# Reversed context rows from selection products in place of 46 row transfers, pads and mask pieces rearranged

**Trace summary.** How to read it: one execution, slowest core, us unless ns; L and a number is a source line. 1 busy time by engine, 2 the same in 40 slices (tenths; PEclk the granted TensorE clock), 3 DMA queues, 4 the chain that set the end, 5 groups by cost and what they waited for, 6 DMA issues and landing times.

```text
span 415.7 us, 10810 instructions
## 1 busy us (share of the span) xinstructions
PE 328.3 (79%) x2684; PEld 252.8 (61%) x2685; DVE 308.2 (74%) x1293; ACT 219.8 (53%) x587; POOL 156.2 (38%) x185
## 2 busy tenths in 40 slices
PE   4891019997026487989899997999999999999973
PEld 3680019997012353455545556999999999996442
DVE  3863789999992188788979523777777777875787
ACT  3574035323910177686871114666666666661990
POOL 3000701000000002777776750566666667665000
PEclk9996556555555697999999998999999999999998
DMA  8701247998512000223225984456565545538994
GB/s 257 213 11 31 62 141 212 287 250 198 122 50 55 17 2 27 97 104 109 103 103 179 215 293 124 136 179 171 162 170 156 147 141 177 143 117 292 424 345 152
DMA packets 50101, 64.19 MB, mean 154 GB/s; under 512 B 11406, under 2 KB 41868, under 8 KB 49039
## 3 DMA queue, kind: packets, MB, share of 16 engines
q1 hardware_dynamic: 42975, 46.82, 39.1%
q0 software_dynamic: 6864, 16.86, 11.7%
q10 hardware_dynamic: 224, 0.06, 0.1%
HBM read 35.39 MB, written 30.28 MB: 158 GB/s over the span
## 4 chain that ended last, share of the span: by engine, by line
PE 42%; DVE 24%; SPq 12%; ACT 7%; DMA 7%; issue 5%; POOL 2%; ACTq 1%; DVEq 0%; POOLq 0%
PE psT L1246 8%; PE psC L1246 8%; PE psT L1256 8%; PE psT L1142 8%; SPq L480 6%; PE psD L1236 4%; ACT back L937 3%; SPq L535 2%; DVE R L1434 2%; DMA back<-results 2%; DMA mask_skew<-mask 2%; DVE V L1509 2%; POOL slot_rows L697 2%; DVE F L1432 2%; DVE M L1440 1%
## 5 line engine op out<-in xcount | busy, mean ns | idle before, releaser
L697 POOL DMA_INDIRECT slot_rows<-stage,slot x64 | 62.2, 972 | 31.9 <-issue 16.5
L1142 PE MATMUL psT<-x2T,sw 128*128 128x512 f32 x128 | 58.0, 594 | 0.5 <-DVE silu L1540 0.5
L706 POOL DMA_INDIRECT results<-ys_near,idx x40 | 39.4, 985 | 36.6 <-issue 21.7
L1256 PE MATMUL psT<-w,hgT 128*128 x158 | 47.2, 382 | 0.6 <-DVE ys_far L1724 0.6
L706 POOL DMA_INDIRECT results<-ys_far,idx x39 | 38.4, 984 | 20.9 <-issue 15.9
L1246 PE MATMUL psT<-xsT,w_now 128*128 128x128 f32 x320 | 43.1, 279 | 0.0
L916 ACT ACTIVATE w_now<-w 128x256 f32 x79 | 32.9, 417 | 15.7 <-issue 13.5
L1246 PE MATMUL psC<-xsT,w_now 128*128 128x128 f32 x312 | 41.2, 275 | 0.0
L1731 DVE COPY w_now<-w 128x256 f32 x79 | 25.8, 327 | 19.6 <-issue 9.2
L1246 PEld LDWEIGHTS psT<-xsT,w_now 128*128 128x128 f32 x320 | 39.9, 196 | 0.1
L1142 PEld LDWEIGHTS psT<-x2T,sw 128*128 128x128 f32 x128 | 23.1, 190 | 24.6 <-issue 22.0
(11 more groups left out here) (289 smaller groups left out, 727.8 us busy)
## 6 DMA issues: line engine op xcount, KB each, us to landing
xs<-slot_rows SPq DMA_DIRECT2D x79, 129.0 KB, 2.2
back<-results SPq DMA_DIRECT2D x8, 1024.0 KB, 12.1
slot_rows<-fill SPq DMA_DIRECT2D x32, 129.0 KB, 4.7
xk<-in_x SPq DMA_DIRECT2D x4, 1024.0 KB, 10.2
out<-xk SPq DMA_DIRECT2D x7, 512.0 KB, 6.4
w<-in_L_ffn_We SPq DMA_DIRECT2D x1, 2048.0 KB, 12.4
b<-in_L_ffn_be SPq DMA_DIRECT2D x1, 2048.0 KB, 12.7
slot_rows<-stage,slot POOLq DMA_INDIRECT x64
```

The source lines that it names most:

```text
L697: pool.indirect_dma_start(out=slot_rows, out_offset=bass.IndirectOffsetOnAxis(ap=slot[:, w, T:T + 1], axis=0), in_=stage[:, T, :], in_offs ...
L706: pool.indirect_dma_start(out=results, out_offset=bass.IndirectOffsetOnAxis(ap=idx[:, u:u + 1], axis=0), in_=ys(u), in_offset=None, bounds ...
L1142: mm = pe.matmul(psT[m][w][:, :, :].rearrange("p a b -> p (a b)"), (sw1, sw3)[w][:, c, m * P:(m + 1) * P], x2T[:, g, c, :], start=(c == 0) ...
L1256: pe.matmul(psY[c % 2], hgT[:, (c - 2) % 4, :], w2f[:, bass.ds(e, D)], start=True, stop=True).then_inc(y_done, 1)
```

**Timings so far.**

- median of 3 runs: 416.08 us (415.12 to 416.7)
- the profiled execution's own time: 417.44 us
- its span, first to last instruction: 415.7 us
- mean granted TensorE clock: 0.858 of full
- PE busy: 328.3 us (79%)
- DVE busy: 308.2 us (74%)
- ACT busy: 219.8 us (53%)
- POOL busy: 156.2 us (38%)

**Task.**

```
x: (4, 1024, 256)   ctx_1024: (4, 77, 256)
a = layernorm(x)
D = pairwise_euclidean(ctx, a)            # per batch 77 x 1024
R = dtw_cost(D)                           # r = d + min(up, left, diag), row after row
path = backtrack(R)                       # from the last cell to the first
expanded[j] += ctx[i]  for (i, j) on path # 1024 x 256
x = x + expanded
xf = layernorm(x)
gate: softmax, best 2 of 4 groups, best 2 of 16 experts
y = sum over the two experts of weight * ((silu(xf We1 + be1) * (xf We3 + be3)) We2 + be2)
z = (silu(xf ws1 + bs1) * (xf ws3 + bs3)) ws2 + bs2
out = x + y + z
```

**Change tried.** The 47 transfers of `ctx2` are gone. POOL splits `ctx_sb` itself (77 rows) into `ctx_split`, as soon as it has landed, and builds `pick`, a 77 x 110 matrix of zeros and ones. PE multiplies `pick` with `ctx_split` in seven pieces of 468 columns, and ACT copies each product into `ctx_parts`. A product with one 1 in a column copies a bf16 value exactly. `ctx_split` lies on the last rows of `R`, so forward row t = 24 waits for the seven products (its offset divided by a row's bytes, less two). PE multiplies the gate weights with the 77 rows once, and the reversed copy `ctxR` is gone. ACT's list is rearranged around it, and the 32 means of x (L812 before) are spread over the last five turned groups. SP's zero pads now wait only for the last piece of x. The mask goes out in three pieces and comes back in two, the first read with rows 13 to 45.

```diff
-MASK_CUTS = (30, 14, 5, 0)
-MASK_READS = ((14, NT), (5, 14), (0, 5))
+MASK_CUTS = (28, 13, 0)
+MASK_READS = ((13, NT), (0, 13))
...
+PICK = 7
...
+PW = 3 * B * XW // PICK
...
+    split_at = m_at - size([CTX, 3, B, XW], BF16)
+    ctx_split = place("ctx_split", [CTX, 3, B, XW], BF16, at=[split_at])
+    split_row = (split_at - r_at) // (4 * W)
...
-    ctx_sb_at = top[0]
...
-    ctx_rest = place("ctx_rest", [KR, B, D], at=[ctx_sb_at])
-    ctx2 = place("ctx2", [KR, B, D])
+    ctx_rest = place("ctx_rest", [CTX, B, D])
...
-    ctxR = place("ctxR", [P, KC, B, NT], at=[v_at + size([P, CTX, CH], F32)])
-    assert v_at + size([P, CTX, CH], F32) + size([P, KC, B, NT], F32) <= raw_at
+    pick_at = v_at + size([P, CTX, CH], F32)
+    pick = place("pick", [CTX, KR], BF16, at=[pick_at])
+    assert pick_at + size([CTX, KR], BF16) <= raw_at
...
-            sp.dma_start(ctx2[0:BACK, :, :], ctx[:, 0:BACK, :].rearrange("b i d -> i b d")).then_inc(ctx2_loaded, 16)
-            for i in range(NT):
-                sp.dma_start(ctx2[BACK + i:BACK + i + 1, :, :],
-                             ctx[:, CTX - 1 - i:CTX - i, :].rearrange("b i d -> i b d")).then_inc(ctx2_loaded, 16)
-
...
-            pool.wait_ge(ctxT_ready, 2 * KC)
-            flipped = bass.AP(tensor=ctxT, offset=CTX - 1, ap=[[KC * B * CTX, P], [CTX, KC * B], [-1, NT]])
-            pool.tensor_copy(ctxR[:, :, :, :].rearrange("p c b i -> p (c b) i"), flipped).then_inc(ctx_reversed, 1)
-            pool.wait_ge(ctx2_loaded, 16 * (NT + 1))
-            pool.wait_ge(ctx_turned, 1)
-            pool.tensor_copy(ctx_rest[:, :, :], ctx2[:, :, :])
-            pool.tensor_copy(ctx_parts[:, 0, :, 0:D], ctx2[:, :, :]).then_inc(split_step, 1)
+            pool.memset(pick[:, :], 0.0).then_inc(pick_ready, 1)
+            pool.wait_ge(ctx_loaded, 16)
+            pool.tensor_copy(ctx_rest[:, :, :], ctx_sb[:, :, :])
+            pool.tensor_copy(ctx_split[:, 0, :, 0:D], ctx_sb[:, :, :]).then_inc(split_step, 1)
...
-            pool.tensor_tensor(ctx_rest[:, :, :], ctx_rest[:, :, :], ctx_parts[:, 0, :, 0:D],
+            pool.tensor_tensor(ctx_rest[:, :, :], ctx_rest[:, :, :], ctx_split[:, 0, :, 0:D],
...
-            pool.tensor_copy(ctx_parts[:, 1, :, 0:D], ctx_rest[:, :, :]).then_inc(split_step, 1)
+            pool.tensor_copy(ctx_split[:, 1, :, 0:D], ctx_rest[:, :, :]).then_inc(split_step, 1)
...
-            pool.tensor_tensor(ctx_rest[:, :, :], ctx_rest[:, :, :], ctx_parts[:, 1, :, 0:D],
+            pool.tensor_tensor(ctx_rest[:, :, :], ctx_rest[:, :, :], ctx_split[:, 1, :, 0:D],
...
-            pool.tensor_copy(ctx_parts[:, 2, :, 0:D], ctx_rest[:, :, :]).then_inc(split_step, 1)
+            pool.tensor_copy(ctx_split[:, 2, :, 0:D], ctx_rest[:, :, :]).then_inc(split_step, 1)
+
+            pool.wait_ge(pick_ready, 1)
+            for lo, hi, base, step in ((0, BACK, 0, -1), (BACK, KR, 1 - CTX, 1)):
+                pool.affine_select(out=pick[:, lo:hi], in_=pick[:, lo:hi], compare_op=ALU.not_equal, fill=1.0, base=base,
+                                   pattern=[[step, hi - lo]], channel_multiplier=1).then_inc(pick_ready, 1)
...
-            left, whole = ctx_rest[:, :, 0:E + 1], ctx2[:, :, 0:E + 1]
+            left, whole = ctx_rest[:, :, 0:E + 1], ctx_sb[:, :, 0:E + 1]
...
-            pool.tensor_copy(ctx_parts[:, 0, :, D:XW], whole).then_inc(split_step, 1)
+            pool.tensor_copy(ctx_split[:, 0, :, D:XW], whole).then_inc(split_step, 1)
...
-                pool.tensor_tensor(left, left, ctx_parts[:, part, :, D:XW], ALU.subtract).then_inc(split_step, 1)
+                pool.tensor_tensor(left, left, ctx_split[:, part, :, D:XW], ALU.subtract).then_inc(split_step, 1)
...
-                ins = pool.tensor_copy(ctx_parts[:, part + 1, :, D:XW], left)
+                ins = pool.tensor_copy(ctx_split[:, part + 1, :, D:XW], left)
...
+            def mean_rows(lo, hi):
+                for T in range(lo, hi):
+                    if T >= 2:
+                        act.wait_ge(x_mean_step, T - 1)
+                    act.activation(psC[0][:, T % 2 * D:T % 2 * D + D], xk[:, T, 0:D], ACT.Copy, scale=-1.0 / D,
+                                   accum_out=xk[:, T, XM:XW]).then_inc(x_mean_step, 1)
+
...
-                act.activation(ctx_rest[:, b, :], ctx2[:, b, :], ACT.Copy, scale=-1.0 / D,
+                act.activation(ctx_rest[:, b, :], ctx_sb[:, b, :], ACT.Copy, scale=-1.0 / D,
...
+            act.wait_ge(mean_step, B)
+            act.activation(ctx_sb[:, :, E:E + 1], ctx_mean[:, :].unsqueeze(2), ACT.Copy)
+            act.activation(ctx_sb[:, :, 0:E], psQ, ACT.Copy, scale=-0.5).then_inc(ctx_gate_read, 1)
+            turned_rows(0)
...
-            act.wait_ge(mean_step, B)
-            act.activation(ctx2[:, :, E:E + 1], ctx_mean[:, :].unsqueeze(2), ACT.Copy)
-            act.activation(ctx2[:, :, 0:E], psQ, ACT.Copy, scale=-0.5).then_inc(ctx_gate_read, 1)
-            turned_rows(0)
...
+            turned_rows(2)
...
-            for n in range(2, 8):
+            for n in range(PICK):
+                act.wait_ge(ctx_picked, n + 1)
+                act.activation(ctx_parts[:, :, :, :].rearrange("r s b d -> r (s b d)")[:, PW * n:PW * n + PW],
+                               psC[n % 2][0:KR, 0:PW], ACT.Copy).then_inc(picks_copied, 1)
+            act.wait_ge(picks_copied, PICK)
+            for n in range(3, 8):
...
+                mean_rows(6 * (n - 3), 6 * (n - 2))
...
-
-            for T in range(TILES):
-                if T >= 2:
-                    act.wait_ge(x_mean_step, T - 1)
-                act.activation(psC[0][:, T % 2 * D:T % 2 * D + D], xk[:, T, 0:D], ACT.Copy, scale=-1.0 / D,
-                               accum_out=xk[:, T, XM:XW]).then_inc(x_mean_step, 1)
+            mean_rows(30, TILES)
...
-            pe.wait_ge(ctx_reversed, 1)
...
-                    pe.matmul(psQ[0:BACK, b, :], ctxT[:, c, b, 0:BACK], gwT[:, c, :], start=(c == 0), stop=(c == KC - 1))
-                for c in range(KC):
-                    mm = pe.matmul(psQ[BACK:KR, b, :], ctxR[:, c, b, :], gwT[:, c, :],
-                                   start=(c == 0), stop=(c == KC - 1))
+                    mm = pe.matmul(psQ[:, b, :], ctxT[:, c, b, :], gwT[:, c, :], start=(c == 0), stop=(c == KC - 1))
...
+                if n == 2:
+                    pe.wait_ge(parts_ready, 3)
+                    pe.wait_ge(pick_ready, 3)
+                    for k in range(PICK):
+                        if k >= 2:
+                            pe.wait_ge(picks_copied, k - 1)
+                        pe.matmul(psC[k % 2][0:KR, 0:PW], pick[:, :],
+                                  ctx_split[:, :, :, :].rearrange("i s b d -> i (s b d)")[:, PW * k:PW * k + PW],
+                                  start=True, stop=True).then_inc(ctx_picked, 1)
...
-            pe.wait_ge(parts_ready, 3)
+            pe.wait_ge(picks_copied, PICK)
...
+                if t + 2 == split_row:
+                    dve.wait_ge(ctx_picked, PICK)
```

More of the change, by code:

```diff
@@ L130, in build @@
     eps = place("eps", [P, 1])
-    ctx_mean = place("ctx_mean", [KR, B])
+    ctx_mean = place("ctx_mean", [CTX, B])
     low = top[0]
@@ L253, in build @@
     psW = psD[0][:, 0, 0:KC * E].rearrange("p (c e) -> p c e", c=KC)
-    psQ = psC[1][0:KR, 0:B * E].rearrange("i (b e) -> i b e", b=B)
+    psQ = psC[1][0:CTX, 0:B * E].rearrange("i (b e) -> i b e", b=B)
     psL = psD[0][:, :, :].rearrange("p a b -> p (a b)").rearrange("p (t e) -> p t e", e=E)
@@ L312, in build @@
     ctx_loaded = sem("ctx_loaded")
-    ctx2_loaded = sem("ctx2_loaded")
     ramp_ready = sem("ramp_ready")
-    ctx_reversed = sem("ctx_reversed")
+    ctx_picked = sem("ctx_picked")
+    picks_copied = sem("picks_copied")
+    pick_ready = sem("pick_ready")
     cst_ready = sem("cst_ready")
```

**Forecast.** The prediction took late zero pads behind 46 row transfers on SP, POOL slowing the first root, and late mask pieces as the bounds; 6.7 + 4.3 + 6.0 + 0.6 = 17.6 us, from 416.08 to 398.5 us, range 395.0 to 402.5.

**Effect.** New time over old: 0.9613, so faster.

| | before | after |
|---|---|---|
| median of 4 runs, us (lowest to highest) | 415.6 (414.27 to 416.7) | 400.52 (398.83 to 400.74) |
| profiled execution, us | 417.44 | 400.65 |
| its span, us | 415.7 | 398.5 |
| last root ends, us | 60.28 | 49.53 |
| first forward row starts, us | 60.9 | 50.2 |

The changed kernel is faster: ratio 0.9613 [0.9569, 0.9657], 16.1 us of 415.6 by the ratio and 15.1 by the medians. The forecast was 398.5 us in a range of 395.0 to 402.5 us; the measured 400.52 us lies in it, 2.0 us above the forecast. In the profiled executions the span fell by 17.2 us, of which 16.94 us had been gained when PE turned the mask. The part behind it took 0.3 us less.

What follows compares the result with a forecast made beforehand.

Steps and rivals of the forecast that it cites:

- Pads, 6.7 us: Zero pads on SP wait for x alone, so DVE's first root starts at 37.19 instead of 43.89 us: 6.7 us.
- First root without POOL, 4.3 us: DVE's first root, no longer beside POOL's split, takes 2.18 us in place of 6.48: 4.3 us, bounds 0 and 4.5.
- Split moved to 5 us, at nothing: POOL's context split, run from 5.1 to 14.4 us beside DVE's statistics of x, costs nothing.
- The rival that the split slows the statistics: DVE's statistics lose up to 4.5 us beside POOL's split and the whole front moves: 403.0 us; chance 0.05.
- Mask pieces, 6.0 us: New mask pieces let PE turn the mask 6.9 us after the last backward row instead of 13.0; 6.0 us taken.
- PE's clock at the mask, 0.6 us: No idle gap before PE turns the mask, so no granted clock of 0.50 there: 0.6 us, bounds 0 and 1.25.
- ACT's order and the deadlines: Work due at forward rows 8, 20 and 24 all hides, with 1.1, 1.4 and 0.7 us to spare.
- the rival of a new wait: One of three forward-row deadlines is missed; about 400.5 us if PE's clock gain at the mask fails too; chance 0.06.
- if DVE idles on the picks: Sign in the forward rows that would prove the prediction wrong; it expected no DVE idle at rows 8, 20 and 24.
- 65.4 us, 0.7 us before row 24: Forward rows: the seventh pick product needs five copies after the third band at 62.0 us, ready at 65.4 us.
- a slow first root: DVE's first root stays long because its length comes from something other than POOL: 402.8 us; chance 0.04.
- a slower clock late in the kernel: From about 165 to 400 us PE is granted less, mean 0.92 costing 20 us: about 418.5 us; chance 0.02.

Runs made afterwards that it cites:

- pads_late: Changed kernel, but SP holds the zero pads back until the second band's inverse root is done: ratio 0.9818 to the kernel before, span 408.7 us.
- split_late: Changed kernel, but POOL starts the context's split only after the first band's inverse root, beside the roots: ratio 0.9776 to the kernel before, span 409.1 us.
- both repeats: The changed kernel run again, unedited, on two other chips: ratios 0.9623 and 0.9579 to the kernel before.
- mask_old: Changed kernel with the old mask cuts, four writes and reads in three pieces: ratio 0.98 to the kernel before, span 408.8 us.
- mask_new: Kernel before with only the new mask cuts: ratio 0.977 to the kernel before, profiled execution 414.13 us.
- pads_first: Kernel before with only the zero pads moved ahead of the 46 row transfers on SP, waiting for x alone: ratio 0.9978 to the kernel before.

**Why the prediction was right, and where it was off.**

**Pads, 6.7 us: right.** The first root began at 37.41 us, forecast 37.19, 6.5 us earlier, since `inv` itself came at 36.65 + 0.63 = 37.28 us in place of 37.15. `pads_late` gives the time back.

**First root without POOL, 4.3 us: right.** It took 2.2 us as forecast, and `split_late` brings the 3.34 us of its last pair back. The length worked out from the slope of the other roots (0.66, 0.70 and 0.76 us) was measured as 0.69, 0.69 and 0.76. The roots ended at 49.53 us, forecast 49.3, and the rows began at 50.2, forecast 49.9.

**Split moved to 5 us, at nothing: right.** Statistics beside it took 2.70 and 2.71 us. POOL was done at 13.96 us, before the two-input steps of 14.92 us, so the 1.1 us that might have been lost there were never at stake. The rival that the split slows the statistics is out.

**Mask pieces, 6.0 us: right.** 13.0 us became 6.8 us, and both swaps of the cuts give 5.9 to 6.2 us. Little of the stretch is idle now: E, a write of 2.36 us, reads issued over 2.45 us on SP and ACT, and 2.13 us for the last to land.

**PE's clock at the mask, 0.6 us: half of it, or not to be told.** The clock rose as forecast, from 0.50 to 1.00. But the stretch behind the mask shrank only from 275.2 to 274.9 us. The turns gained next to nothing by it: the first gather behind them came 1.93 us after the first turn before and 1.90 us after it now. The first two gathers did gain: the first took 0.54 us for 0.88, and the third began 3.56 us after the first turn in place of 4.01, 0.45 us sooner. What of this reaches the end can't be read from 0.3 us, since that stretch differs by up to 4.2 us between profiles of one program. That it came out at 275 us in both kernels was luck in part: eleven of the twelve profiles of the experiments have 277 us or more.

**ACT's order and the deadlines: one missed in part of the executions.** Row 8's band was ready at 54.89 + 0.84 = 55.73 us, against 54.3 us forecast, and row 8 began at 55.89 us: of 1.1 us to spare 0.2 were left. The forecast gave PE 1 us for the context's gate products, because they are half as many. It took 2.26 us from 49.68 us for 16 of them, where the 32 of before had taken some 1.9 us; the number of products was the wrong measure. Row 20's held too. Row 24 held in the first execution and was missed by 1.4 us in both repeats. This is the rival of a new wait, which had 0.06. By the prediction's own sign, "if DVE idles on the picks", its account of the front failed in these executions. The step that failed is "65.4 us, 0.7 us before row 24": it counted the third band, the copies and the turns between PE and ACT, and left out PE itself, whose gate products ahead of the picks are 1.6 us and 0.7 us longer at the low clock. The copies were as estimated (a pair in 1.29 us), while the rival had blamed them. The picks came 3.3 us later at the low clock, and the 0.7 us to spare could not hold that. That the profiled execution of the result had the high clock, and so no wait, was luck.

**The sum.** For the profiled execution I forecast 399.8 us, and 400.65 us was measured: 0.85 us off, of which 0.4 us is the span (17.2 us gained for 17.6: 0.3 us by the clock term, 0.3 us by the front, 0.2 us the other way by the mask) and 0.4 us the time outside it. For the median 398.5 us was forecast and 400.52 us measured. The greater part of that miss, 1.2 us, is the step from the one to the other: the profiled execution of before lay 1.36 us above its median, and I took the same off the kernel after, whose profiled execution lay 0.13 us above its own. That offset was the chance of one execution, not a property of the program; the runs of one kernel lie some 2 us apart.

The rivals of a slow first root, of a slower clock late in the kernel and of a change without effect are out. The root took 2.2 us. The granted clock was 0.97 or more in each 50 us from 150 to 350 us in the first execution; it was 0.93 from 200 to 250 us in the repeats, but the kernel before has such a stretch too (0.93 from 150 to 200 us). And `pads_late` and `mask_old` each give back their part.

**What to carry to other kernels.**

Look in a queue for what stands behind a long burst of small transfers, and move the rare, short ones that others wait for ahead of it; then check what the burst itself holds up next, since with the burst left in place the earlier pads gained nothing. When an operation takes several times its length, hold it against the same line at a place where the other engine is idle: the difference is what that neighbour costs, and the neighbour can be moved beside work that it doesn't touch. A deadline met by less than a microsecond has to be worked out at both levels of PE's clock whenever PE lies in its chain.

**What was not expected of the hardware.**

- The granted clock after the same idle (15.7 us) and the same work behind it differs between executions of one program: it rose to 1.00 for some 3 to 4 us, or stayed at 0.50 throughout. Over the nine profiles with that order of work it rose in five.
- A warm-up of 16 products took 6.51 us behind 8.4 us of idle PE, and 5.09 us behind 17.4 us of it: the grant rose in its second 2 us (0.76 from 119 to 121 us) in place of its last (0.50 until 133 us, 0.86 from there to 135 us). The length of the idle stretch doesn't decide it: the same warm-up took 5.29 us behind 9.4 us of idle in `mask_new` and 5.08 us behind 6.9 us in `pads_first`. What does was not tried.
- Two writes from 64 alternate partitions landed later than one from all 128. For the middle piece of 15 rows SP could issue the reads 4.8 us after the first of the two writes went out, 0.5 us of it the second's issue, and 2.5 us after the single write in the kernel after; the same bytes moved. Whether the number of writes, the alternate partitions or the split table does it was not separated.
- Contention between DVE's two-input operations and POOL was dear for both in `split_late`: `rest` on 512 elements 1.41 us for 0.69, the pair `ends` 3.34 for 0.76, POOL's subtraction 3.09 for 2.07.
